# Second attention of a fused two-layer kernel: the values become 32-column weights, the probabilities stream past them

### What does this kernel compute?

```python
x = x + attention0(layernorm(x), ctx, mask, ...)   # 32 heads of 128, weights 4096 x 512
x = x + quantised_ffn(layernorm(x), w)             # 512 x 512
# third: grouped attention, 32 heads of 16, 8 key/value heads, 4 query heads (rep) on each
q = (layernorm(x) @ Wq).reshape(128, 32, 16);  k = (ctx @ Wk).reshape(128, 8, 16);  v = (ctx @ Wv).reshape(128, 8, 16)
k, v = repeat(k, 4), repeat(v, 4)                  # over heads
probs = softmax(q @ k.T * 16 ** -0.5)              # per head, 128 x 128
x = x + (probs @ v).reshape(128, 512) @ Wo         # Wo: 512 x 512
x = x + layernorm(x) @ W.T + bias + lora(...)      # 512 x 512
```

### What was edited?

The values of each key/value head are stored as 128 x 32 weights, 16 columns of values and 16 of zeros; the half `r` decides which 16. The four heads of a unit write to the four quarters (32 partitions each) of a bank, so the output comes out transposed, and `transpose_out1` is gone. A second set of weights, `count`, is ones where the values stand, so the same stream of probabilities gives the sums at the same place. Units 0 and 1, 2 and 3, 4 and 5 go in pairs, 6 and 7 singly. The transposed probabilities are kept in two free raw buffers, so their copies no longer wait for `attend1`. The division is over 128 x 256 twice. `Wo`'s rows are loaded in the new order by 16 transfers instead of one. The high part of the last weight (`w1`) is copied by GpSimd instead of ScalarE.

```diff
-        v1 = sb("v1", [P, KVH, HV], F32)
+        v1 = sb("v1", [P, KVH, TILE], F32)          # TILE = P // 4
+        count = sb("count", [P, 2, TILE], F32)
-        PT1 = [PT, Ksb]
-        o1 = Qsb
+        PT1 = [raw[PIECES.index(("o", G - 2 + r)) % N_RAW][:, :].rearrange("p (i c n) -> p i c n", i=REP, c=REP)
+               for r in range(2)]
+        o1, inv1 = Qsb, PT
-        OUT_UNITS = ((0, REP), (REP, UNITS - 2), (UNITS - 2, UNITS))
-        OUT_BANKS = (pX, pA, pX)
-        OUT_CHUNKS = (slice(0, DC - 1), slice(DC - 1, DC))
+        OUT_BANKS = (pX, pA)
+        OUT_CHUNKS = (slice(0, 2), slice(2, DC))
...
+                if piece[0] == "wo1":
+                    rows = wo1.rearrange("(b i d) (r m n) -> i r d m b n", b=2, i=REP, r=2, m=2)
+                    into = source(piece).rearrange("p (m b n) -> p m b n", m=2, b=2)
+                    for g in range(KVH):
+                        r, i = divmod(g, REP)
+                        at = i * TILE + r * HD1
+                        for b in range(2):
+                            sp.dma_start(into[at:at + HD1, :, b], rows[i, r, :, :, b])                                .then_inc(raw_in[PIECES.index(piece) % N_RAW], 16)
+                    return
...
             lo(("wo1", 0))
+            pool.wait_ge(w1_merged, DC)
+            pool.wait_ge(*slot_free(("w1", 0)))
+            for cols in QUARTERS:
+                pool.tensor_copy(part(("w1", 0), 0)[:, cols], source(("w1", 0))[:, cols]).then_inc(w1_hi, 1)
             lo(("w1", 0))
...
-            copy(v1[:, :, 0:HD1], pK[:, P:KVN].rearrange("p (g d) -> p g d", g=KVH), v1_out)
+            act.wait_ge(v1_ones, 4)
+            for r in range(2):
+                copy(v1[:, r * REP:(r + 1) * REP, r * HD1:(r + 1) * HD1],
+                     pK[:, P + r * HALF:P + (r + 1) * HALF].rearrange("p (g d) -> p g d", g=REP), v1_out)
...
-                if n == 2:
-                    act.wait_ge(w1_merged, DC)
-                    act.wait_ge(*slot_free(("w1", 0)))
-                if 2 <= n < 2 + DC:
-                    cols = slice((n - 2) * D, (n - 1) * D)
-                    copy(part(("w1", 0), 0)[:, cols], source(("w1", 0))[:, cols], w1_hi)
-            for r in range(2):
-                act.wait_ge(ot_done, r + 1)
-                copy(oT[0][:, OUT_CHUNKS[r], :], chunked(O1T[r])[:, OUT_CHUNKS[r], :], o_hi)
+            for m in range(2):
+                act.wait_ge(o1_done, m + 1)
+                copy(oT[0][:, OUT_CHUNKS[m], :], chunked(o1)[:, OUT_CHUNKS[m], :], o_hi)
...
-            def attend1(n):
+            def attend1(n, units):
                 r, c = divmod(n, REP)
-                span = [n < end for _, end in OUT_UNITS].index(True)
-                pe.wait_ge(pt1_out, n + 1)
+                m = c // 2
+                pe.wait_ge(pt1_out, n + units)
...
-                for i in range(REP):
-                    at = (c * REP + i) * HV
-                    mm = pe.matmul(OUT_BANKS[span][:, at:at + HV], PT1[n % 2][:, i * P:(i + 1) * P],
-                                   v1[:, r * REP + i, :], start=True, stop=True)
+                at, width = c % 2 * P, units * P
+                for what in range(2):
+                    for i in range(REP):
+                        stat = count[:, r, :] if what else v1[:, r * REP + i, :]
+                        mm = pe.matmul(OUT_BANKS[m][i * TILE:(i + 1) * TILE, what * 2 * P + at:what * 2 * P + at + width],
+                                       stat, PT1[r][:, i, c:c + units, :], start=(r == 0 and what == 0),
+                                       stop=(r == 1 and c + units == 2 * m + 2 and what == 1))
                 mm.then_inc(pv1_done, 1)
...
-                if n > 0:
-                    attend1(n - 1)
-            transpose_out1(0)
-            attend1(UNITS - 1)
+                if n in (2, 4, 6):
+                    attend1(n - 2, 2)
+                if n == UNITS - 1:
+                    attend1(n - 1, 1)
+            attend1(UNITS - 1, 1)
             pe.wait_ge(*hi_ready(("wo1", 0)))
             pe.wait_ge(*lo_ready(("wo1", 0)))
-            output1(0, ((0, 0), (0, 1)))
-            transpose_out1(1)
-            output1(0, ((1, 0),))
+            output1(0, ((0, 0), (0, 1), (1, 0)))
             output1(1, ((0, 0), (0, 1), (1, 0)))
...
             def probs1_out(n):
                 dve.wait_ge(t1_done, n + 1)
-                wait(dve, pv1_done, n - 1)
-                dve.tensor_copy(PT1[n % 2][:, :], (pQ, pV)[n % 2][:, :]).then_inc(pt1_out, 1)
+                dve.tensor_copy(PT1[n // REP][:, :, n % REP, :],
+                                (pQ, pV)[n % 2][:, :].rearrange("p (i k) -> p i k", i=REP)).then_inc(pt1_out, 1)
-                rs1 = rsum1[:, first * REP:end * REP]
-                link(dve.reciprocal(rs1, heads[:, :, HD1]))
...
+            def out_norm1(m):
+                dve.wait_ge(pv1_done, (3, 5)[m])
+                bank, cols = OUT_BANKS[m], slice(m * 2 * P, (m + 1) * 2 * P)
+                link(dve.reciprocal(inv1[:, cols], bank[:, 2 * P:4 * P]))
+                dve.tensor_tensor(o1[:, cols], bank[:, 0:2 * P], inv1[:, cols], ALU.mult).then_inc(o1_done, 1)
+            def out_lo1(m):
+                dve.wait_ge(o_hi, m + 1)
+                sub_hi(oT[1][:, OUT_CHUNKS[m], :], chunked(o1)[:, OUT_CHUNKS[m], :], oT[0][:, OUT_CHUNKS[m], :], o_lo)
...
-                if n >= UNITS - 3 and n < UNITS - 1:
-                    out_norm1(n - UNITS + 3)
-            for span, chunk in enumerate(OUT_CHUNKS):
-                if span == 1:
-                    out_norm1(2)
-                dve.wait_ge(o_hi, span + 1)
-                sub_hi(oT[1][:, chunk, :], chunked(O1T[span])[:, chunk, :], oT[0][:, chunk, :], o_lo)
+                if n == UNITS - 2:
+                    out_norm1(0)
+            out_lo1(0)
+            out_norm1(1)
+            out_lo1(1)
```

More of the change, by code:

```diff
@@ L39 @@
 UNITS = 2 * REP
-HV = HD1 + 1
+TILE = P // 4
 KVC = 3 * P
@@ L140, in build_program @@
         aT = [pair(f"aT{i}", [P, GH, P]) for i in range(2)]
-        v1 = sb("v1", [P, KVH, HV], F32)
+        v1 = sb("v1", [P, KVH, TILE], F32)
+        count = sb("count", [P, 2, TILE], F32)
         nm1 = sb("nm1", [P, UNITS, REP], F32)
-        rsum1 = sb("rsum1", [P, H1], F32)
         st6 = [sb(f"st6_{i}", [P, 6], F32) for i in range(4)]
@@ L168, in build_program @@
         LAST = (pA, pX)
-        XQT, X2T, Q1, Q1T, O1T, X3T, X4 = (pT, pV), (pV, pS), (pK, pY), (pX, pA), (pS, pK), (pS, pK), (pT, pX)
+        XQT, X2T, Q1, Q1T, X3T, X4 = (pT, pV), (pV, pS), (pK, pY), (pX, pA), (pS, pK), (pT, pX)
         raw_in = [sem(f"raw_in{i}") for i in range(N_RAW)]
@@ L209, in build_program @@
         t1_done, pt1_out, pv1_done, o1_done = sem("t1_done"), sem("pt1_out"), sem("pv1_done"), sem("o1_done")
-        ot_done, o_hi, o_lo, wo_done = sem("ot_done"), sem("o_hi"), sem("o_lo"), sem("wo_done")
+        o_hi, o_lo, wo_done = sem("o_hi"), sem("o_lo"), sem("wo_done")
         x3n_done, x3t_done, x3_hi, x3_lo, w1_done, x4_done = [
@@ L216, in landed @@
             i = PIECES.index(piece)
-            return raw_in[i % N_RAW], 16 * (i // N_RAW + 1)
+            return raw_in[i % N_RAW], 16 * (i // N_RAW + (2 * KVH if piece[0] == "wo1" else 1))
         def place(sems, engine_of, piece):
@@ L278, in load @@
                     sp.wait_ge(*lo_ready(PIECES[i - N_RAW]))
+                if piece[0] == "wo1":
[7 more added lines that the diff above has]
+                    return
                 src = (w0[L0_PIECES.index(piece)] if piece[0] in "qkvo" else
-                       {"wkv": wkv, "wq1": wq1, "wo1": wo1, "w1": w1T}[piece[0]])
+                       {"wkv": wkv, "wq1": wq1, "w1": w1T}[piece[0]])
                 sp.dma_start(source(piece), src).then_inc(raw_in[i % N_RAW], 16)
@@ L332, in _ @@
             pool.tensor_tensor(r2[:, :], mse[:, :], mhalf[:, :], ALU.pow).then_inc(r2_done, 1)
-            pool.memset(v1[:, :, HD1:HV], 1.0).then_inc(v1_ones, 1)
+            pool.memset(v1[:, :, :], 0.0).then_inc(v1_ones, 1)
+            pool.memset(count[:, :, :], 0.0).then_inc(v1_ones, 1)
+            pool.wait_ge(v1_ones, 2)
+            for r in range(2):
+                pool.memset(count[:, r, r * HD1:(r + 1) * HD1], 1.0).then_inc(v1_ones, 1)
             pool.memset(block8[:, :], 1.0).then_inc(block_chain, 1)
@@ L854, in _ @@
             lora(3, pQ)
-            pe.wait_ge(v1_out, 1)
+            pe.wait_ge(v1_out, 2)
             def transpose_half(e, bank, src, said):
@@ L908, in probs1 @@
                 mm.then_inc(t1_done, 1)
-            def attend1(n):
+            def attend1(n, units):
                 r, c = divmod(n, REP)
-                span = [n < end for _, end in OUT_UNITS].index(True)
-                pe.wait_ge(pt1_out, n + 1)
+                m = c // 2
+                pe.wait_ge(pt1_out, n + units)
                 if n == 0:
[L915 to L919, removed]
-                for i in range(REP):
-                    at = (c * REP + i) * HV
```

(17 more changed lines are left out.)

### What did one profiled run look like?

How to read it: one execution, slowest core, us unless ns; L and a number is a source line. 1 busy time by engine, 2 the same in 40 slices (tenths; PEclk the granted TensorE clock), 3 DMA queues, 4 the chain that set the end, 5 groups by cost and what they waited for, 6 DMA issues and landing times.

```text
span 171.8 us, 2527 instructions; the slowest of 8 cores (169.4 to 171.8 us)
## 1 busy us (share of the span) xinstructions
PE 162.0 (94%) x884; PEld 129.2 (75%) x884; DVE 137.1 (80%) x189; ACT 125.0 (73%) x232; POOL 32.6 (19%) x41
## 2 busy tenths in 40 slices
PE   5967999999999999999999999999999887999993
PEld 2445888768887888888888888888886374999763
DVE  0488969489888889989989999968897798966282
ACT  2159879788959988996997987886988228893010
POOL 2220000000000500300300030400001999781010
PEclk9999999999999999999999999999999999999699
DMA  4999999999999999999999999999972000000001
GB/s 119 259 313 341 305 365 350 332 347 353 336 351 339 353 339 335 338 339 289 317 338 345 340 346 343 345 348 330 304 272 61 0 4 0 0 2 4 0 0 61
DMA packets 7789, 42.38 MB, mean 247 GB/s; under 512 B 1121, under 2 KB 1377, under 8 KB 3170
## 3 DMA queue, kind: packets, MB, share of 16 engines
q1 hardware_dynamic: 7632, 41.96, 73.0%
q10 hardware_dynamic: 146, 0.26, 0.5%
HBM read 41.96 MB, written 0.26 MB: 246 GB/s over the span
## 4 chain that ended last, share of the span: by engine, by line
PE 74%; DMA 12%; DVE 6%; ACT 3%; issue 2%; SPq 0%; DVEq 0%; ACTq 0%
DMA raw<-in_w 12%; PE pY L607 10%; PE pV L607 8%; PE pK L607 6%; PE pQ L607 6%; PE pX L650 4%; PE pS L676 4%; PE pQ L626 3%; PE pV L626 3%; PE pA L697 3%; PE pX L922 3%; PE pK L626 3%; PE pY L945 3%; DVE w_lo L992 2%; PE pT L650 2%
## 5 line engine op out<-in xcount | busy, mean ns | idle before, releaser
L992 DVE TENSOR_TENSOR w_lo<-raw,w_hi 128x2048 fp32r<-128x2048 f32 (+1 forms) x49 | 74.0, 1546 | 10.3 <-ACT w_hi L400 10.2
L400 ACT ACTIVATE w_hi<-raw 128x512 fp32r<-128x512 f32 (+1 forms) x55 | 67.6, 1267 | 9.7 <-DMA raw<-in_w 9.6
L364 POOL TENSOR_TENSOR pb<-pb,mb 128x512 f32<-128x512 f32 x5 | 8.5, 1700 | 91.0 <-DMA pb<-in_pos_bias 91.0
L355 POOL TENSOR_TENSOR w_lo<-raw,w_hi 128x512 fp32r<-128x512 f32 x12 | 15.0, 1275 | 3.8 <-ACT w_hi L400 2.0
L439 ACT ACTIVATE Pr<-S,nmax 128x128 f32<-128x128 f32 x32 | 12.4, 393 | 2.8 <-DVE nmax L1061 2.8
L327 POOL TENSOR_TENSOR rs<-ve,mhalf 128x1 f32<-128x1 f32 x4 | 2.2, 556 | 38.3 <-DVE ve L1014 38.3
L697 PEld LDWEIGHTS pA<-PT,V 128*128 128x128 f32 x60 | 7.9, 191 | 1.2 <-issue 0.5
L676 PEld LDWEIGHTS pS<-kT,qT 128*128 128x128 f32 x64 | 8.1, 192 | 0.6 <-ACT qT L400 0.4
L676 PE MATMUL pS<-kT,qT 128*128 128x128 f32 x64 | 8.4, 275 | 0.0
L607 PE MATMUL pY<-w_hi,aT_hi 128*128 128x512 f32 x28 | 8.3, 418 | 0.0
L697 PE MATMUL pA<-PT,V 128*128 128x128 f32 x60 | 8.0, 275 | 0.0
(11 more groups left out here) (289 smaller groups left out, 372.2 us busy)
## 6 DMA issues: line engine op xcount, KB each, us to landing
raw<-in_w SPq DMA_DIRECT2D x32, 1024.0 KB, 11.9
pb<-in_pos_bias SPq DMA_DIRECT2D x8, 256.0 KB, 12.3
spare<-in_ffn_w SPq DMA_DIRECT2D x1, 1024.0 KB, 13.0
raw<-in_wq SPq DMA_DIRECT2D x1, 1024.0 KB, 9.9
raw<-in_wo SPq DMA_DIRECT2D x1, 1024.0 KB, 8.1
raw<-in_w1T SPq DMA_DIRECT2D x1, 1024.0 KB, 6.5
raw<-in_wkv SPq DMA_DIRECT2D x1, 768.0 KB, 12.6
craw<-in_ctxT SPq DMA_DIRECT2D x1, 256.0 KB, 5.1
```

Of the source, the lines that this page charges most:

```text
L355: ins = pool.tensor_tensor(part(piece, 1)[:, c * n:(c + 1) * n], src[:, c * n:(c + 1) * n], part(piece, 0)[:, c * n:(c + 1) * n].bitcast(F ...
L364: pool.tensor_tensor(bias, bias, mb[:, :].unsqueeze(1).to_broadcast([P, GH, P]), ALU.add)\
L400: act.activation(dst, src, ACT.Copy).then_inc(said, 1)
L992: dve.tensor_tensor(dst, src, hi.bitcast(F32), ALU.subtract).then_inc(said, 1)
```

### What were the times without the change?

| | |
|---|---|
| time, median of 3 runs | 174.2 us (173.47 to 175.88) |
| the profiled execution's own time | 173.96 us |
| its span, slowest core (all cores) | 171.8 us (169.4 to 171.8) |
| TensorE busy | 162.0 us, 94% |
| VectorE busy | 137.1 us, 80% |
| ScalarE busy | 125.0 us, 73% |
| GpSimd busy | 32.6 us, 19% |
| mean granted TensorE clock, cores 0 to 7 | 0.990, 0.999, 1.000, 0.999, 0.999, 1.000, 1.000, 1.000 |

### What did the forecast say?

The prediction took TensorE to bound the eight attention units, without pause from 147.7 to 156.7 us. The loop's end slipping 0.5 us and a serial tail longer by 1.9 us gave 176.6 us, range 171.5 to 182.5.

### What happened to the run time?

The kernel now needs 4.5% more time.

The changed kernel took 181.35 us (180.61 to 182.86, 4 runs) against 174.04 us (173.47 to 175.88, 4 runs) on the same chip: ratio 1.0453, 95% interval 1.0404 to 1.0502. It is slower by 4.5%.

The account below looks back on a forecast made before the run.

Parts of the forecast that it names:

- The 16 loads are covered: Loading Wo in 16 transfers: claimed, together with GpSimd's copies, to be covered, with no time added to the sum.
- GpSimd's copies: High part of w1 copied by GpSimd: claimed to be covered, with no time added to the sum.
- the half clock in the output product: Output product after the second attention: its clock of 0.63 would perhaps be gone; six matmuls were put at 1.5 us.
- in steps: New attend: quarters overlap only partly, nine half-steps of 0.22 us, about 1.9 us a pair of units.
- four abreast: New attend, in the strongest way to end faster: the four quarters run together and a pair costs 0.9 us.
- the ways to end faster: Strongest one: quarters four abreast, reciprocal no dearer than the multiply, loop at VectorE's pace, 170.5 us; faster by over 2%: 0.12.
- the loop end 0.5 us later: Loop of eight units: gains nothing from the new attend, and its end slips by some 0.5 us.
- the tail: Serial stretch from the end of unit 6's transposes: 9.9 us against 8.0 now, +1.9 us in the sum.
- +2.4: Whole forecast loss: +0.5 us from the loop's end and +1.9 us from the tail, giving 176.6 us.
- The wide reciprocal: Division over 256 columns: 6 ns a column, 1.6 us each, both reciprocals on the path.

### Why was the prediction right in part and wrong in size?

The prediction was 176.6 us, range 171.5 to 182.5; the changed kernel took 181.35 us. The range held it and the forecast had the direction, though a time within 2% had been given the same chance, 0.44, as the loss of over 2% that came. The forecast loss was 2.4 us, the measured one 7.3, because one term was taken as zero.

**The main cause is a transfer queue, not the attention.** Wo's rows, loaded in the new order by 16 transfers of 64 KB in place of one of 1 MB, held SyncE's queue for 9.05 us on the slowest core. Behind them stood three LoRA transfers, the last of them half a kilobyte. It was issued 7.35 us later than before (127.28 against 119.93 us), and the first LoRA product, and with it all that follows, waited: that product started 4.2 us late on that core, and the first scores product of the second attention, behind it, at 148.00 us instead of 142.61. With one transfer and everything else changed the kernel took 176.12 us; with the 16 transfers as the only change to the kernel before it took 179.3 us against 173.43 (3.0%, interval 2.4 to 3.7). By medians and by ratios that makes the transfers' share 4.6 to 5.9 us, about 5 either way.

**"The 16 loads are covered" was the step that failed.** The prediction put them at nothing and gave no reason. Wo itself is covered, but the prediction did not ask what waits behind it in the same queue. With the three LoRA transfers issued ahead of the 16, the kernel took 176.71 us, the same as with one transfer within the intervals, although Wo's own transfers started later still. GpSimd's copies, the other half of that step, were covered: from the addition of the output product to `y` to the end the kernel took 8.1 us at full clock before and after. The Trainium skill (DMA: Bandwidth & Descriptors, Bandwidth) advises batches of 1 MiB and more, a rule it draws from loads that GpSimd issued. The trace agrees in direction for loads issued by SyncE: the DMA engines were fully busy at 190 GB/s during the 16 transfers and at 332 GB/s in the same place before. But that lower rate was not what cost the time here, since the reordered kernel has the 16 transfers too.

**The clock made the wait dearer on half of the cores.** The prediction hoped that the half clock in the output product would go away. It did not on the slowest core (granted clock 0.59 after, 0.63 before), and a new low came: TensorE was busy 1.16 of 4.70 us while it waited for the LoRA weight, and then ran at 0.60, so that the two LoRA products took 3.39 us in place of 1.72. On three more cores they took 2.51 to 3.05 us. On the other four, three of which had waited too, they took 1.72 to 1.96 us. What decides between them stays open.

**The quarters overlap almost fully, not in steps.** The new product of probabilities and values writes four heads to the four 32-partition quarters of a bank. The prediction gave it 1.9 us for two units of four heads, from two fp32 passes on one quarter that can't run side by side. Two units took 1.00 us in 16 passes of 256 columns, 63 ns a pass, where a fp32 pass of 512 columns on the whole array takes 0.43 us. That is the case of four abreast (0.9 us) that the prediction had put among the ways to end faster. It is also what the Trainium skill (TensorEngine Tiling (Array Packing), Overview) says of 32-column tiles, up to 4x: by the passes' own rate, 0.215 us for 256 columns, this is 3.4 times.

**But it gained only 0.65 us in the loop of eight units.** This product fell from 4.8 to 3.1 us for the first six units, yet from the first scores product to the end of the last unit's transposes the loop went only from 14.55 to 13.90 us at full clock. TensorE was busy for 13.79 of 14.60 us before and for 12.66 of 13.90 after. So its work fell by only 1.1 us (the transposes behind the product took 0.59 us where they had taken 0.48), and its waits grew from 0.8 to 1.2 us, chiefly for the exponentials (0.8 us) and VectorE's copies (0.3 us).

**The stage came near its forecast partly by luck.** The prediction let the loop end 0.5 us later and the tail, from the end of unit 6's transposes, grow by 1.9 us, from 8.0 to 9.9. At full clock that point came 1.2 us earlier (11.9 us after the first scores product in place of 13.05), and the tail grew by 3.0 us, from 6.5 to 9.5. The 8.0 held the output product at half clock, while the 9.9 reckoned it at full clock; on the slowest core, where the clock fell both times, the tail took 10.8. So +2.4 had been forecast and +1.8 came, from two misses of opposite sign.

**The wide reciprocal was right.** The prediction had 1.6 us for 256 columns, worked out from the two narrow ones; it took 1.76 us, both times on the path. With both replaced by copies of 0.42 us (no division), and Wo in one transfer, the kernel took 173.49 us, 2.6 us less, and level with the kernel before (ratio 0.9997, 0.9966 to 1.0028). So the two reciprocals are what the new attention loses in sum: without them its savings pay for the rest of its longer tail. The tail from the last transposes to the addition to `y` grew from 5.0 to 7.5 us at full clock, and the stage by 1.8 us. The Trainium skill (VectorE: DVE Perf Modes, Walkthrough: the 8-slice pipeline in each mode) describes the reciprocal as an iterative divide with a repeat count of 8. The trace agrees that a column is dear: (1758 - 198) / 248 = 6.3 ns against 1.0 ns for the multiply.

The sum of the 7.3 us, in the order of the terms: the queue about +5 (forecast 0), the stage at full clock +1.8 (forecast 2.4), the rest clock and core-to-core spread. In the profiled execution the slowest core also lost 1.0 us behind the stage, where the clock that had fallen in the output product was still low: the seven products that follow took 2.58 us in place of 1.53.

### What carries over to other kernels?

When one transfer is cut into many, look not only at when its own data is needed but at every transfer that stands behind it in that queue; a half-kilobyte one can be the one on the path, and putting it first cost nothing that could be measured here. When a layout change makes a product cheaper by repeating a small quantity over many columns, price the operations on that quantity at the new width first, above all a reciprocal. Work taken from one engine need not shorten its stage by as much when it also waits for two others: here 1.7 us of products less gave 0.65 us.

### What did the runs show of the hardware that was not expected?

- Four fp32 products with 32-column weights on the four quarters run side by side: 16 passes of 256 columns in 1.00 us, weight loads included.
- A transfer of 64 KB to 16 partitions in 2 KB pieces held SyncE's queue for 0.42 to 0.58 us in most cases, more than the 0.33 us of Wo's single transfer of 1 MB to 128 partitions; one of them took 1.94 us.
- How late the stage starts varies from core to core in one execution, from nothing (142.41 us on core 2) to 5.4 us. What decides which core is hit was not tried. Nor was it tried why the last six matmuls of the output product met the lower clock on core 0 alone before and on cores 0 and 4 after.
